# Axial attention on 8 images: two residual sets, q and k written in place, k in blocks of two channels

**Profile.** How to read it: one execution, slowest core, us unless ns; L and a number is a source line. 1 busy time by engine, 2 the same in 40 slices (tenths; PEclk the granted TensorE clock), 3 DMA queues, 4 the chain that set the end, 5 groups by cost and what they waited for, 6 DMA issues and landing times.

```text
span 2948.0 us, 63296 instructions
## 1 busy us (share of the span) xinstructions
PE 2646.6 (90%) x21504; PEld 2407.2 (82%) x21504; DVE 1453.6 (49%) x2436; ACT 807.8 (27%) x1921; POOL 683.0 (23%) x865
## 2 busy tenths in 40 slices
PE   8998999989999899998999989998999989999863
PEld 8997888878888788877888788887888878889642
DVE  2235444564446544474444744448444474445762
ACT  1224222332224322242222422224222242223410
POOL 1111222222222222222222212222222222222331
PEclk9999999999999999999999999999999999999986
DMA  6550889868998689976899778997788868897899
GB/s 190 161 171 15 301 301 306 275 227 289 315 311 278 224 298 313 303 265 235 301 311 315 261 238 303 307 310 254 242 301 304 294 230 272 299 313 245 310 396 389
DMA packets 284100, 808.75 MB, mean 274 GB/s; under 512 B 20992, under 2 KB 21632, under 8 KB 283904
## 3 DMA queue, kind: packets, MB, share of 16 engines
q1 hardware_dynamic: 148736, 537.66, 50.0%
q10 hardware_dynamic: 135168, 268.45, 29.8%
HBM read 537.59 MB, written 268.44 MB: 273 GB/s over the span
## 4 chain that ended last, share of the span: by engine, by line
PE 44%; DMA 30%; issue 13%; DVE 6%; POOL 2%; ACT 1%; SPq 1%; POOLq 0%; ACTq 0%; DVEq 0%
PE psum L412 29%; DMA out<-x 15%; DMA x<-x 13%; PE psum L397 8%; DVE x L732 3%; PE psum L433 2%; DMA out<-QK 2%; POOL pr L332 1%; PE psum L525 1%; PE psum L467 1%; POOL s_hl L307 1%; PE psum L503 1%; PE psum L460 1%; PE psum L423 1%; ACT s_hl L597 1%
## 5 line engine op out<-in xcount | busy, mean ns | idle before, releaser
L412 PE MATMUL psum<-wqkv,x 128*128 128x192 f32 x8192 | 1459.7, 334 | 96.9 <-DMA x<-x 66.2
L412 PEld LDWEIGHTS psum<-wqkv,x 128*128 128x128 f32 x8192 | 1380.2, 195 | 142.4 <-issue 99.7
L732 DVE SCALAR_TENSOR_TENSOR x<-psum,bias_o,x 128x1024 f32<-128x1024 f32 x472 | 605.4, 1284 | 278.2 <-PE psum L397 146.1
L763 DVE TENSOR_TENSOR qk_t<-psum,bias_qkv 128x256 f32<-128x256 f32 x512 | 217.1, 424 | 907.7 <-PE psum L412 907.3
L397 PE MATMUL psum<-s_hl,wo_hi 128*128 (+1 forms) x1024 | 469.3, 458 | 121.0 <-DVE x L732 83.1
L618 ACT ACTIVATE v_t<-psum 128x128 f32<-128x128 f32 x512 | 141.9, 277 | 1332.5 <-DVE qk_t L763 1332.3
L397 PE MATMUL psum<-s_hl,wo_lo 128*128 (+1 forms) x1024 | 413.7, 404 | 0.0
L397 PEld LDWEIGHTS psum<-s_hl,wo_hi 128*128 128x128 f32 x1024 | 199.2, 195 | 188.3 <-DVE x L732 103.6
L307 POOL TENSOR_TENSOR s_hl<-S_late,s_hl (+1 forms) x182 | 231.6, 1273 | 289.1 <-ACT s_hl L597 244.8
L280 POOL COPY QK<-qk_t 128x512 f32 (+1 forms) x256 | 149.7, 615 | 640.5 <-DVE qk_t L763 640.5
L286 POOL TENSOR_TENSOR pr<-pr,rs 128x256 f32<-128x256 f32 x128 | 78.5, 613 | 650.6 <-DVE rs L744 650.6
(11 more groups left out here) (41 smaller groups left out, 1858.6 us busy)
## 6 DMA issues: line engine op xcount, KB each, us to landing
x<-x ACTq DMA_DIRECT2D x256, 1024.0 KB, 7.5
x<-x SPq DMA_DIRECT2D x472, 512.0 KB, 6.3
out<-x SPq DMA_DIRECT2D x472, 512.0 KB, 7.0
QK<-x SPq DMA_DIRECT2D x40, 512.0 KB, 5.7
out<-QK SPq DMA_DIRECT2D x40, 512.0 KB, 8.5
wqkv<-wqkv_t SPq DMA_DIRECT2D x1, 384.0 KB, 7.0
qk_t<-wo_t SPq DMA_DIRECT2D x2, 128.0 KB, 7.8
bias_qkv<-qkv_b SPq DMA_DIRECT2D x1, 64.0 KB, 7.0
```

The costliest lines, as they stand in the source:

```text
L412: last = nc.tensor.matmul(bank[p % 2][:, r * 3 * D:(r + 1) * 3 * D], x1[slot][:, k, at:at + W], wqkv[:, k, :], start=(k == 0), stop=(k == ...
L732: nc.vector.scalar_tensor_tensor(out=x_in, in0=ps.rearrange("p a n -> p (a n)"), scalar=bias_o[:, o:o + 1], in1=x_in, op0=ALU.add, op1=ALU ...
L763: nc.vector.tensor_tensor(qk_t[:, :, j:j + 2, 2 * p // PAIRS, :], bank[p % 2][:, 0:6 * D].rearrange("p (r q d) -> p q r d", r=2, q=3)[:, 0:2],
```

**Starting point.**

| what | value |
|---|---|
| profiled execution, its time and span | 2949.89 us, 2948.0 us |
| TensorE busy, weight loads busy | 2646.6 us (90%), 2407.2 us (82%) |
| VectorE, ScalarE, GpSimd busy | 1453.6, 807.8, 683.0 us |
| granted TensorE clock, mean | 0.969 of full speed |
| chain that ended last | PE 44%, DMA 30%, issue 13%, DVE 6% |
| moved by DMA | 808.75 MB, mean 274 GB/s |
| residual store, issue to landing, 512 KB (median) | 7.0 us |
| residual load, issue to landing, 512 KB (median) | 6.3 us |
| x load for q, k, v, 1024 KB (median) | 7.5 us |
| addition to qk_t, 128x256, x512 (mean) | 424 ns |
| copy qk_t to QK on GpSimd, x256 | 149.7 us busy, 615 ns each |
| weight load of the q, k, v matmul (L412), of the channel transposes (L525), median | 190 ns, 260 ns |
| channel transposes (L525), x1024 | 157.8 us busy, 154 ns each |

**Reference program.**

```python
qkv = jnp.einsum('bchw,oc->bohw', x, qkv_w) + qkv_b[None, :, None, None]
q, k, v = jnp.split(qkv, 3, axis=1)
attn_h = jax.nn.softmax(jnp.einsum('bqhw,bkhw->bwqk', q, k), axis=-1)
out_h = jnp.einsum('bwqk,bkhw->bqhw', attn_h, v)
attn_v = jax.nn.softmax(jnp.einsum('bqhw,bkhw->bhqk', q, k), axis=-1)
out_v = jnp.einsum('bhqk,bkhw->bqhw', attn_v, v)
out = gamma * (out_h + out_v)
out = jnp.einsum('bchw,oc->bohw', out, out_w) + out_b[None, :, None, None]
return out + x
```

**Change tried.** The residual tiles become two sets, used by even and odd steps: the load of the next step's tile waits for the store of the step before, not for that of this step. VectorE writes q and k straight from PSUM to their place, in two instructions, and GpSimd's copies and their semaphore are gone. Q stays as rows by channels; K is held as blocks of two channels by 128 rows. The row energies read Q and K there. The scores are shifted and exponentiated in place (es goes), bd and v_t share memory with pt, and bd is set to zero at the start of every image. TensorE's loops over steps and the other engines' loops over channel groups are unrolled. The end uses 7 sets for residuals instead of 6.

```diff
-SETS = 6
+SETS = 7
...
-        QK = sb("QK", [P, 2, H, D])
+        QK = sb("QK", [P, 2 * H * D])
+        Q = QK[:, 0:H * D].rearrange("p (h d) -> p h d", d=D)
+        K = QK[:, H * D:2 * H * D].rearrange("p (e h c) -> p e h c", h=H, c=2)
...
-        x2 = [sb(f"x2_{o}", [P, ROWS * W]) for o in range(OC)]
+        x2 = sb("x2", [P, 2, OC, ROWS * W])
...
-        es = [sb(f"es{i}", [P, GPAIRS, D]) for i in range(2)]
...
+        bd = pt[1][:].rearrange("p (j a) d -> p j (a d)", a=2)
+        v_t = pt[0][:].rearrange("p (j a) d -> p j a d", a=2)
...
         def channels_of(i, q):
 
-            per = D // CG // 4
-            return QK[:, bass.ds(i // per, 1), :, bass.ds((i % per) * 4 * CG + q * CG, CG)]\
-                .rearrange("p o w c -> p (o w) c")
+            ch = (i * 4 + q) * CG
+            if ch < D:
+                return Q[:, :, ch:ch + CG]
+            return K[:, (ch - D) // 2:(ch - D + CG) // 2, :, :]
+
+        def kept_in(i, q):
+
+            if (i * 4 + q) * CG < D:
+                return ch_bank[q].rearrange("p (c w) -> p w c", c=CG)
+            return ch_bank[q].rearrange("p (e c w) -> p e w c", e=CG // 2, c=2)
...
             def load(b, s, o, t):
 
-                sp.wait_ge(stored[o], 16 * t + 1)
-                sp.dma_start(x2[o][:], xo[b, o, :, bass.ds(s * (ROWS * W), ROWS * W)]).then_inc(x2_loaded[o], 16)
+                sp.dma_start(x2_set(t, o), xo[b, o, :, bass.ds(s * (ROWS * W), ROWS * W)]).then_inc(x2_loaded[o], 16)
...
                 for o in range(OC):
                     sp.wait_ge(added, OC * t + o + 2)
-                    sp.dma_start(yo[b, o, :, bass.ds(s * (ROWS * W), ROWS * W)], x2[o][:]).then_inc(stored[o], 16)
-                    if o > 0:
-                        load(*following, o - 1, t + 1)
-                load(*following, OC - 1, t + 1)
+                    sp.wait_ge(stored[o], 16 * t + 1)
+                    sp.dma_start(yo[b, o, :, bass.ds(s * (ROWS * W), ROWS * W)], x2_set(t, o)).then_inc(stored[o], 16)
+                    load(*following, o, t + 1)
...
-            def copy_qk(b, s):
-
-
-                pool.wait_ge(qk_kept, qk_due)
-                pool.reg_add(qk_due, qk_due, PAIRS)
-                for q in range(2):
-                    nc.gpsimd.tensor_copy(QK[:, q, bass.ds(s * ROWS, ROWS), :],
-                                          qk_t[:, q].rearrange("p j a d -> p (j a) d")).then_inc(qk_stored, 1)
...
-                        row = qk_t[:, :, 2 * x + y // 2, y % 2, :]
-                        last = nc.tensor.matmul(e_ps[x * D:(x + 1) * D, y * D:(y + 1) * D], row[:, 0], row[:, 1],
-                                                start=True, stop=True)
+                        row = s * ROWS + y % 2 * PAIRS + 2 * x + y // 2
+                        last = nc.tensor.matmul(e_ps[x * D:(x + 1) * D, y * D:(y + 1) * D], Q[:, row, :],
+                                                K[:, :, row, :], start=True, stop=True)
...
                             last = nc.tensor.transpose(ch_bank[q][:, c * P:(c + 1) * P],
-                                                       QK[:, ch // D, :, ch % D], ident[:])
+                                                       Q[:, :, ch] if ch < D else K[:, (ch - D) // 2, :, ch % 2],
+                                                       ident[:])
...
                 if second:
-                    round_of_steps(b, 0)
-                    with pe.Fori(1, STEPS // ROUND) as r:
+                    for r in range(STEPS // ROUND):
                         round_of_steps(b, r)
...
-                dve.wait_ge(ev_done, t + 1)
-                dve.wait_ge(qk_stored, 2 * t + 1)
                 for p in range(PAIRS):
                     dve.wait_ge(qkv_done, t * PAIRS + p + 2)
-                    j = 2 * p % PAIRS
-                    nc.vector.tensor_tensor(qk_t[:, :, j:j + 2, 2 * p // PAIRS, :],
-                                            bank[p % 2][:, 0:6 * D].rearrange("p (r q d) -> p q r d", r=2, q=3)[:, 0:2],
-                                            bias2, ALU.add).then_inc(qk_kept, 1)
+                    both = bank[p % 2][:, 0:6 * D].rearrange("p (r q d) -> p q r d", r=2, q=3)
+                    rows = bass.ds(s * ROWS + 2 * p, 2)
+                    nc.vector.tensor_tensor(Q[:, rows, :], both[:, 0], bias_q, ALU.add)
+                    nc.vector.tensor_tensor(K[:, :, rows, :].rearrange("p e r c -> p r e c"),
+                                            both[:, 1].rearrange("p r (e c) -> p r e c", c=2),
+                                            bias_k, ALU.add).then_inc(qk_kept, 1)
...
-                dve.wait_ge(v_exp, t + 1)
+                dve.wait_ge(pv_done, t + 1)
                 dve.wait_ge(v_max, t + 2)
-                nc.vector.tensor_tensor(es[0][:], pairs(e_ps), over(mx[0], D), ALU.subtract).then_inc(v_sub, 1)
+                nc.vector.tensor_tensor(pr[0][:], pairs(e_ps), over(mx[0], D), ALU.subtract).then_inc(v_sub, 1)
```

More of the change, by code:

```diff
@@ L81, in axial_attention @@
         x1 = [sb(f"x1_{i}", [P, KT, CHUNK * W]) for i in range(SLOTS)]
-        x2 = [sb(f"x2_{o}", [P, ROWS * W]) for o in range(OC)]
-        x_end = [[x2[o][:] for o in range(OC)],
-                 [x1[o // 2][:].rearrange("p k n -> p (k n)")[:, o % 2 * ROWS * W:(o % 2 + 1) * ROWS * W]
+        x2 = sb("x2", [P, 2, OC, ROWS * W])
+        x_end = [[x2[:, n, o, :] for o in range(OC)] for n in range(2)]
+        x_end += [[x1[o // 2][:].rearrange("p k n -> p (k n)")[:, o % 2 * ROWS * W:(o % 2 + 1) * ROWS * W]
                   for o in range(OC)]]
-        x_end += [[QK[:].rearrange("p q r d -> p (q r d)")[:, (n * OC + o) * ROWS * W:(n * OC + o + 1) * ROWS * W]
-                   for o in range(OC)] for n in range(SETS - 2)]
-        qk_t = sb("qk_t", [P, 2, PAIRS, 2, D])
+        x_end += [[QK[:, (n * OC + o) * ROWS * W:(n * OC + o + 1) * ROWS * W]
+                   for o in range(OC)] for n in range(SETS - 3)]
         s_hl = sb("s_hl", [P, 2, 2, PAIRS * W], F32R)
-        v_t = sb("v_t", [P, PAIRS, 2, D])
-        es = [sb(f"es{i}", [P, GPAIRS, D]) for i in range(2)]
         pr = [sb(f"pr{i}", [P, GPAIRS, D]) for i in range(2)]
@@ L99, in axial_attention @@
         rs = [sb(f"rs{i}", [P, GPAIRS]) for i in range(2)]
-        bd = sb("bd", [P, PAIRS, 2 * D])
         pt = [sb(f"pt{i}", [P, GW, D]) for i in range(2)]
-        wo_raw = qk_t[:, 0, :, :, :].rearrange("p j a d -> p (j a d)")
+        bd = pt[1][:].rearrange("p (j a) d -> p j (a d)", a=2)
+        v_t = pt[0][:].rearrange("p (j a) d -> p j a d", a=2)
+        wo_raw = V[:, 0, :, :, :].rearrange("p w j c -> p (w j c)")
         psum = ctx.enter_context(nc.psum_tensor("psum", [P, 8, 512], F32))
@@ L125, in axial_attention @@
         qk_kept = sem("qk_kept")
-        qk_stored = sem("qk_stored")
         v_kept = sem("v_kept")
@@ L137, in axial_attention @@
         pv_done = sem("pv_done")
+        bd_zero = sem("bd_zero")
         bd_ready = sem("bd_ready")
@@ L208, in _, with x2_set @@
             opened(sp, *stored)
+            def x2_set(t, o):
+                return x2[:, bass.ds(t & 1, 1), o, :].rearrange("p i n -> p (i n)")
             def load(b, s, o, t):
-                sp.wait_ge(stored[o], 16 * t + 1)
-                sp.dma_start(x2[o][:], xo[b, o, :, bass.ds(s * (ROWS * W), ROWS * W)]).then_inc(x2_loaded[o], 16)
+                sp.dma_start(x2_set(t, o), xo[b, o, :, bass.ds(s * (ROWS * W), ROWS * W)]).then_inc(x2_loaded[o], 16)
             def step(b, s, following):
@@ L230, in _, with load_end @@
                 step(b, STEPS - 1, (b + 1, 0))
-            def load_end(s):
-                for o in range(OC):
[L236 to L246, removed]
+            def load_end(s, o):
+                n = s % SETS
+                if s >= SETS:
+                    sp.wait_ge(end_stored[n][o], stores(n, s // SETS))
+                sp.dma_start(x_end[n][o], xo[B - 1, o, :, s * ROWS * W:(s + 1) * ROWS * W])\
+                  .then_inc(end_loaded[n][o], 16)
+            for o in range(OC):
+                sp.wait_ge(stored[o], 16 * (B - 1) * STEPS + 1)
+                load_end(1, o)
+            sp.wait_ge(qkv_done, B * STEPS * PAIRS + 1)
+            for o in range(OC):
+                load_end(2, o)
+            sp.wait_ge(eh_done, B * GROUPS + 1)
+            for s in range(3, SETS):
+                for o in range(OC):
+                    load_end(s, o)
             for s in range(STEPS):
@@ L251, in _ @@
                       .then_inc(end_stored[s % SETS][o], 16)
-                if s + SETS < STEPS:
-                    load_end(s + SETS)
+                    if s > 0 and s - 1 + SETS < STEPS:
+                        load_end(s - 1 + SETS, o)
             for n in range(SETS):
@@ L264, in _ @@
                                     pattern=[[-1, P]], channel_multiplier=1).then_inc(ident_ready, 1)
-            opened(pool, qk_stored, late_kept, v_norm, h_norm, s_lo)
```

(64 more changed lines are left out.)

**After the run.** Change in run time: +2.6%.

The kernel after takes 3,028.73 us (median; 3,007.16 to 3,030.98) against 2,948.72 us before (four runs each): ratio 1.0255, 95% interval 1.0197 to 1.0313. It is slower, by 2.0% to 3.1%.

The account below looks back on a forecast made before the run. The prediction took TensorE to bound the kernel, with transfers close behind. Its terms, 55 - 30 + 15 + 4 + 12 = 56 us gained, gave a forecast of 2,890 us, range 2,835 to 2,950 us.

Parts of the forecast that it names:

- Where the kernel is bound: One image's streaming stretch of 281 us: TensorE bounds it, busy 264.74 us, with DMA close behind at 0.88 of its time.
- The residual waits: Projection waiting for the residual addition, 83.1 us over 82 waits: two sets let loads start beside stores, taking 55 us away.
- The waits for x: TensorE's q, k, v matmuls waiting for x, 66.2 us over 51 waits: paired stores and loads add 30 us.
- The way to slower: Bursts delay x in a third of 84 residual steps, 113 us instead of 30; about 3,000 us; slower by over 1%: 0.09.
- The clock: TensorE's slow clock after gaps: some 12 us of clock regained.
- The k blocks: Channel transposes: 512 of 1024 may load weights in 190 ns instead of 260 ns; 21 us estimated, 15 us taken.
- The seventh set at the end: The DMA-bound end, share 1.00 at 390 GB/s: a seventh residual set saves about 4 us.

**Why the prediction was wrong.**

It forecast 2,890 us, faster by 2%; the kernel takes 3,028.73 us, 2.55% more than before (1.0197 to 1.0313). The main cause: a residual tile's load now goes out right beside its store, so the residual traffic is crowded into the steps that carry residuals, where it takes DMA time from x for q, k, v. x lands in 9.8 us instead of 7.5 us (medians), its slot gives it about 9.4 us (medians 9.5 before, 9.3 after), and TensorE's waits for x grew from 66.2 to 181.2 us. With the loads alone put back behind their stores, and the set a constant, the waits for x were 68.9 us and the ratio to before 1.0042; the constant set alone left the ratio at 1.0204.

The span grew by 77.8 us. It is made up of 115.0 us more waits for x, 35.6 us more busy time of the q, k, v matmuls and 15.9 us more of the column energies, less 59.4 us of residual waits, 19.1 us of such waits in the last stage on tiles that lie in QK, the memory of q and k, and 10.1 us of the channel transposes; the rest comes to nearly nothing.

- **Where the kernel is bound: right.** TensorE with the transfers close behind. But the prediction went by the DMA share of 0.88 averaged over the streaming stretch. The room was there on average only: of the three steps with residuals the second and third are full after the change (shares 1.01 and 0.97 in the round read), and the step without them was filled before (0.98) because the loads trailed behind the stores; after it is 0.63 (means of 21 steps).
- **The residual waits, 55 us to be gained: right.** They fell from 83.1 to 23.7 us, 59.4 us. It left out the residual tiles that lie in QK at the end, where another 19.1 us went (31.5 to 12.4).
- **The waits for x, 30 us to be lost by "denser bursts": the step that failed.** The direction was right and the size was not: 115.0 us more waits. The way to slower that the prediction named, x late by gaps at a price of 113 us with slow clock, is what happened, though being slower by over 1% was given a chance of 0.09 only; the waits alone cost 115.0 us. One x load beside residual traffic took 12.1 us, the next, with little beside it, 5.3 us. The x landing time of 7.5 us should have been set against its lead of half a step, about 9.5 us, before more residual traffic was put beside it.
- **The clock, 12 us to be regained: wrong.** It was to rise with fewer gaps, but the gaps for x are longer than those for the residual were (mean 181.2 / 92 = 1.97 us against 83.1 / 82 = 1.01 us). Behind one of 3.87 us sixteen matmuls took 4.15 us instead of 2.76 us. The mean granted clock of the kernel after was 0.954 to 0.962 in its four runs, against 0.963 to 0.971 in runs of the kernel before, and the q, k, v matmuls were busy 35.6 us longer.
- **The k blocks, 15 us to be gained: half right.** The weight loads of the transposes of k did become shorter (209 ns instead of 260 ns, where 190 ns was hoped for), and the transposes took 10.1 us less (157.8 to 147.7). But the column energies, which read k with a stride between every two channels, took 15.9 us more (86.3 to 102.2), so together the blocks cost 5.8 us. The prediction left the energies out.
- **The seventh set at the end, 4 us: the end gained more, the set's share isn't told apart.** From the last matmul of the column attention on, the span took 155.7 us instead of 166.1 us, with DMA full in both. With the unrolled loops alone and six sets it took 169.9 us, with seven sets and the loads back behind their stores 163.3 us, so the order of the loads seems to bear on the end too; one profile of each doesn't settle it.
- **What the rest of the change costs: little.** With the loads put back 0.42% was left. Unrolling TensorE's loops in the kernel before gave a ratio of 1.0035 (1.0007 to 1.0064).

That two sets can pay was right as an idea. With each load behind the landing of its own tile's store, but fetching two steps ahead, the residual waits stayed low at 24.6 us, the waits for x at 79.4 us, and the kernel took 2,885.97 us, ratio 0.9766 (0.9729 to 0.9803). So x isn't late because TensorE no longer waits for residuals, but because of when the residual loads go out. Issuing each load one tile later, without a wait for the landing, gave waits for x of 138.3 us and a ratio of 0.9948 (0.9919 to 0.9977). That x then loses DMA time to the residuals is read from the landing times and the queues' shares; the runs show that the order decides. How much of the best time is due to the later issue and how much to the longer lead of two steps wasn't separated.

**What to carry to other kernels.**

A wait that looks wasteful may be what spreads one stream's transfers and keeps the DMA engines free for another with a shorter lead; before it is taken away, set the landing time of the tightest transfer beside the time that its buffer gives it (here 7.5 us in about 9.5 us, and 9.8 us after). Here a second buffer paid when it served to fetch further ahead at the old pace (ratio 0.9766), and cost time when it served to issue sooner and in pairs (1.0255). Read DMA shares step by step: an average of 0.88 hid steps that were nearly full and one that was full only by overflow from the others.

**What the runs showed of the hardware.**

- An x transfer of 1 MB took 5.3 us with little beside it and 12.1 us while the other queue moved 2.84 MB of residuals; the load before it in its own queue landed only 2.9 us into that time.
- Reading k in pairs of channels with a stride cost the 2,048 matmuls of the column energies 15.9 us, but the 2,048 of the row energies nothing (87.7 us before and after), with the same access pattern. The five kernels with k in blocks all show it (101.3 to 102.2 us), and with the loops of the kernel before unrolled and k as it was they took 87.4 us. Why only the one is slower wasn't tried.
- The weight loads of a channel transpose took 260 ns where the elements of a channel lie 64 floats apart and 209 ns where they lie 2 apart (medians).
- The unrolled loops of TensorE moved 3.08 MB of instructions instead of 2.06 MB and cost about 0.35%, although the trace shows no longer waits put down to issue (24.7 us against 25.7 us before the q, k, v matmuls).
